# Node stage of a graph layer: trailing record rows zeroed by 13 fixed transfers, two stores of a tile made one

## The diff under test

It puts ytab and sctab into one tensor in memory, stored by one transfer for a tile, with a semaphore of its own beside that of qtab. The tiles of records that lie past the last possible bin end, whose place is known beforehand, are zeroed by 13 transfers of four tiles (512 rows, 528 KB), one ahead of each of the first 13 tiles of SyncE's loop, which is unrolled for 14 tiles. Each tile keeps one fill, that of its bin's last tile.

```diff
-        k.ytab = dram(k, "ytab", [NPAD, D], F32)
-        k.sctab = dram(k, "sctab", [NPAD, D], F32)
+        k.ysctab = dram(k, "ysctab", [2, NPAD, D], F32)
+        k.ytab, k.sctab = (k.ysctab[m:m + 1].rearrange("a n d -> (a n) d") for m in range(2))
...
-        stored = [Signal(sem(f"stored{j}"), 48, lead=1) for j in range(2)]
+        q_stored = [Signal(sem(f"q_stored{j}"), 16, lead=1) for j in range(2)]
+        stored = [Signal(sem(f"stored{j}"), 16, lead=1) for j in range(2)]
...
+        past_bins = range(-(-k.E // P) // CH, TILES // CH)
+        WITH = len(past_bins) + len(past_bins) % 2
+        assert WITH <= NT - 3
...
-                    sp.dma_start(k.qtab[bass.ds(n, 1), :, :].rearrange("a p d -> p (a d)"), qf[:, j, :]).then_inc(stored[j].sem, 16)
+                    sp.dma_start(k.qtab[bass.ds(n, 1), :, :].rearrange("a p d -> p (a d)"), qf[:, j, :]).then_inc(q_stored[j].sem, 16)
                     wait(sp, y_copied, n)
                     rows = bass.ds(n * P, P)
-                    sp.dma_start(k.ytab[rows, :], ysc[:, j, 0, :]).then_inc(stored[j].sem, 16)
-                    sp.dma_start(k.sctab[rows, :], ysc[:, j, 1, :]).then_inc(stored[j].sem, 16)
-                    fill(n, 0)
-                    fill(n, 1)
+                    sp.dma_start(k.ysctab[:, rows, :].rearrange("a p d -> p a d"), ysc[:, j]).then_inc(stored[j].sem, 16)
+                    fill(n)
...
+                chunks = k.rec.rearrange("(c p q) w -> c p q w", p=P, q=CH)
...
-                fill(NT, 1)
-                tiles(sp, tile)
+                for n in range(WITH):
+                    if n < len(past_bins):
+                        sp.dma_start(chunks[past_bins[n]], zer[:, :].unsqueeze(1).to_broadcast([P, CH, RW])).then_inc(filled, 16)
+                    tile(n, n % 2, n // 2, 2)
+                with sp.Fori(0, (NT - 3 - WITH) // 2) as i:
+                    for j in range(2):
+                        tile(i * 2 + (j + WITH), j, i + WITH // 2, 2)
+                for n in range(NT - 3, NT):
+                    tile(n, n % 2, n // 2, NT - 1 - n)
...
-                sp.wait_ge(filled, 16 * (2 * NT + 1))
+                sp.wait_ge(filled, 16 * (NT + len(past_bins)))
...
-                    dve.wait_ge(stored[j].sem, stored[j].of(turn - 1))
+                    dve.wait_ge(q_stored[j].sem, q_stored[j].of(turn - 1))
```

More of the change, by code:

```diff
@@ L272, in stage_nodes @@
         tile_f, past, bin_of, bin_n = sb("tile_f", [P, 8]), sb("past", [P, 8, NT]), sb("bin_of", [P, 8]), sb("bin_n", [P, 4, 8], I32)
-        count_f = sb("count_f", [P, NT + 1])
         petab, acttab = sb("petab", [P, 2, 8], I32), sb("acttab", [P, 2, 8], I32)
-        ends, ends_i, fill_at = sb("ends", [P, NT + 1, 2]), sb("ends_i", [P, NT + 1, 2], I32), sb("fill_at", [P, NT + 1, 4], I32)
+        ends, ends_i, fill_at = sb("ends", [P, NT]), sb("ends_i", [P, NT], I32), sb("fill_at", [P, NT, 2], I32)
         pT = [bank("pT0"), bank("pT1")]
@@ L342, in tile, with fill @@
                     wait(sp, q_feat, n)
-                    sp.dma_start(k.qtab[bass.ds(n, 1), :, :].rearrange("a p d -> p (a d)"), qf[:, j, :]).then_inc(stored[j].sem, 16)
+                    sp.dma_start(k.qtab[bass.ds(n, 1), :, :].rearrange("a p d -> p (a d)"), qf[:, j, :]).then_inc(q_stored[j].sem, 16)
                     wait(sp, y_copied, n)
                     rows = bass.ds(n * P, P)
-                    sp.dma_start(k.ytab[rows, :], ysc[:, j, 0, :]).then_inc(stored[j].sem, 16)
-                    sp.dma_start(k.sctab[rows, :], ysc[:, j, 1, :]).then_inc(stored[j].sem, 16)
-                    fill(n, 0)
-                    fill(n, 1)
-                def fill(n, which):
+                    sp.dma_start(k.ysctab[:, rows, :].rearrange("a p d -> p a d"), ysc[:, j]).then_inc(stored[j].sem, 16)
+                    fill(n)
+                def fill(n):
                     at = []
@@ L355, in fill @@
                         at.append(nc.values_load_multi_w_load_instructions(
-                            fill_at[0:1, bass.ds(n, 1), which + 2 * h:which + 2 * h + 1].rearrange("a b c -> a (b c)"),
+                            fill_at[0:1, bass.ds(n, 1), h:h + 1].rearrange("a b c -> a (b c)"),
                             engines=[mybir.EngineType.SP], min_val=0, max_val=most,
@@ L359, in fill @@
                     sp.dma_start(spots[bass.ds(at[0], P), bass.ds(at[1], RW)], zer[:, :]).then_inc(filled, 16)
-                for x in stored + xt_stored:
+                for x in stored + q_stored + xt_stored:
                     x.credit(sp)
                 spots = k.rec.rearrange("(n q) w -> n (q w)", q=CH)
+                chunks = k.rec.rearrange("(c p q) w -> c p q w", p=P, q=CH)
                 sp.wait_ge(tabs_ready, 1)
@@ L366, in _ @@
                 sp.wait_ge(memsets, 2)
-                fill(NT, 1)
-                tiles(sp, tile)
-                for x in (stored, xt_stored):
+                for n in range(WITH):
[7 more added lines that the diff above has]
+                    tile(n, n % 2, n // 2, NT - 1 - n)
+                for x in (stored, q_stored, xt_stored):
                     wait(sp, x[0], NT // 2)
@@ L422, in _ @@
                 nc.vector.tensor_scalar(halves[:, :], count_i[:, :], -1.0, 0.5, ALU.mult, ALU.add).then_inc(halved, 1)
-                nc.vector.tensor_copy(count_f[:, :], count_i[:, :])
                 nc.vector.tensor_copy(pos[:, :], ind[:, 1, :])
@@ L519, in places @@
                                             end[:, :].unsqueeze(1).to_broadcast([P, 8, NT]), ALU.is_ge)
-                    nc.vector.tensor_scalar_add(ends[:, 0:NT, 0], end[:, :], -1.0)
-                    nc.vector.memset(ends[:, NT, 0:1], 0.0)
-                    nc.vector.tensor_scalar(ends[:, :, 1], count_f[:, :], end[:, NT - 1:NT], None, ALU.add)
+                    nc.vector.tensor_scalar_add(ends[:, :], end[:, :], -1.0)
                     link(nc.vector.tensor_tensor(full[:, :], end[:, :], full[:, :], ALU.subtract))
                     nc.vector.tensor_reduce(out=bin_of[:, :], in_=past[:, :, :], op=ALU.add, axis=AX)
-                    nc.vector.tensor_copy(ends_i[:, :, :], ends[:, :, :])
+                    nc.vector.tensor_copy(ends_i[:, :], ends[:, :])
                     link(nc.vector.tensor_scalar(full[:, :], full[:, :], float(P), -1.0, ALU.mult, ALU.add))
@@ L530, in places @@
                     nc.vector.tensor_scalar(bin_n[:, 3, :], bin_of[:, :], -1.0, 0.0, ALU.add, ALU.max)
-                    nc.vector.tensor_scalar(fill_at[:, :, 0:2], ends_i[:, :, :], 2, 7, ALU.arith_shift_right, ALU.logical_shift_left)
-                    link(nc.vector.tensor_scalar(ends_i[:, :, :], ends_i[:, :, :], CH - 1, None, ALU.bitwise_and))
-                    nc.vector.tensor_scalar(fill_at[:, :, 2:4], ends_i[:, :, :], float(RW), None, ALU.mult)
+                    nc.vector.tensor_scalar(fill_at[:, :, 0], ends_i[:, :], 2, 7, ALU.arith_shift_right, ALU.logical_shift_left)
+                    link(nc.vector.tensor_scalar(ends_i[:, :], ends_i[:, :], CH - 1, None, ALU.bitwise_and))
+                    nc.vector.tensor_scalar(fill_at[:, :, 1], ends_i[:, :], float(RW), None, ALU.mult)
                     def quads(h):
```

## The program it belongs to

```python
xn = _layernorm(x, axis=-1)
# graph convolution: node products, then gathered by edge and summed by edge source
sc_s = xs @ wsc_s * inv;  sc_v = einsum('nud,uv->nvd', xv, wsc_v) * inv   # kept per node
ys = xs @ w1_s * inv;     yv = einsum('nud,uv->nvd', xv, w1_v) * inv      # gathered: ys[dst], yv[dst]
ns = segment_sum(mid_s, src);  nv = segment_sum(mid_v, src)
# linear attention: q, K, V of every node, KV summed over the nodes
Q = elu(q) + 1;  K = elu(k) + 1;  KV = einsum('nshd,nshv->nhdv', K, v)
```

## Baseline

| what | value |
|---|---|
| time, median of 3 runs | 3299.11 us (3293.15 to 3300.22) |
| profiled execution | 3287.93 us, span 3286.2 us |
| node stage's loop over tiles | from about 79 to 334 us |
| granted TensorE clock, 80 to 320 us | 1.00 |
| VectorE busy, 160 to 200 us | 35.66 of 40 us |
| TensorE busy, 160 to 200 us | 33.73 of 40 us |
| DMA share, 160 to 200 us | 0.44, at 149 GB/s |

### Its profile

One profiled execution on the slowest core, in us unless ns is written; L12 is line 12 of the kernel. 1 busy time (PEld: TensorE's weight loads), 2 busy tenths in 40 slices (PEclk: granted clock), 3 DMA queues, 4 the chain that ended last, 5 costly groups with the idle time before them and its releaser, 6 DMA issues. The chain is left out here.

```text
span 3286.2 us, 59426 instructions
## 1 busy us (share of the span) xinstructions
PE 2788.8 (85%) x11626; PEld 1638.4 (50%) x11627; DVE 2295.5 (70%) x7709; ACT 1826.4 (56%) x4317; POOL 1990.0 (61%) x1957
## 2 busy tenths in 40 slices
PE   0888699999999999788988888888887954999997
PEld 0777465565556555433333333333332854566564
DVE  3888677777777777488988988888886864223222
ACT  6444455555555555477777777777775232322222
POOL 4344477777777777577777777777774225233232
PEclk9999899989999999899999999999999755999998
DMA  7444233333333333365666666666667142222210
GB/s 188 147 152 154 99 129 124 126 127 125 127 127 127 126 125 127 120 190 192 198 194 200 199 197 192 199 202 197 192 196 140 59 152 92 63 62 74 94 62 9
DMA packets 239409, 460.33 MB, mean 140 GB/s; under 512 B 54390, under 2 KB 153994, under 8 KB 239096
## 3 DMA queue, kind: packets, MB, share of 16 engines
q0 software_dynamic: 88240, 239.90, 22.6%
q1 hardware_dynamic: 149510, 218.82, 20.9%
q10 hardware_dynamic: 1600, 0.92, 0.1%
HBM read 291.03 MB, written 175.17 MB: 142 GB/s over the span
## 5 line engine op out<-in xcount | busy, mean ns | idle before, releaser
L1047 POOL DMA_INDIRECT s_y<-ytab,s_w x832 | 871.3, 1047 | 266.2 <-issue 236.9
L1170 PE MATMUL s_pO<-s_msg,s_eq 128*128 128x512 f32 x1664 | 907.8, 628 | 144.3 <-DVE s_msg L1141 110.7
L783 POOL DMA_INDIRECT rec<-e_rec,e_place x784 | 759.8, 969 | 265.1 <-issue 205.9
L1092 ACT COPY sums<-s_pO x832 | 481.8, 579 | 283.1 <-PE s_pO L1170 267.6
L1170 PEld LDWEIGHTS s_pO<-s_msg,s_eq 128*128 128x128 f32 x1664 | 296.2, 194 | 547.4 <-issue 533.2
L1131 DVE TENSOR_TENSOR s_ev<-s_y,s_w 128x384 f32<-128x384 f32 x416 | 229.6, 552 | 153.0 <-DMA s_y<-ytab,s_w 136.0
L1166 PE MATMUL s_pO<-s_zero_b 128*128 128x512 bf16 x832 | 321.9, 387 | 0.0
L948 PE MATMUL e_pW<-e_fc,e_h 64*128 64x256 f32 x1568 | 297.6, 459 | 2.7 <-DVE e_rec L877 2.7
L1073 ACT ACTIVATE s_eq<-iota,s_w 128x128 f32<-128x128 f32 x832 | 288.1, 396 | 9.8 <-DMA s_w<-rec 9.8
L876 DVE TENSOR_SCALAR e_rec<-e_pW,e_shb 128x128 f32<-128x128 f32 x392 | 136.1, 347 | 220.2 <-PE e_pW L948 219.2
L2089 PE MATMUL x_pH<-x_xT,x_w 128*128 128x489 f32 (+1 forms) x512 | 221.5, 592 | 19.3 <-ACT x_hid L1993 18.4
(11 more groups left out here) (309 smaller groups left out, 5016.2 us busy)
## 6 DMA issues: line engine op xcount, KB each, us to landing
s_w<-rec SPq DMA_DIRECT2D x208, 528.0 KB
s_y<-ytab,s_w POOLq DMA_INDIRECT x832
rec<-n_zer SPq DMA_DIRECT2D x99, 132.0 KB, 1.7
rec<-e_rec,e_place POOLq DMA_INDIRECT x784
buf<-e_zeros SPq DMA_DIRECT2D x48, 172.0 KB
x_w<-in_L_ffn_w SPq DMA_DIRECT2D x16, 512.0 KB, 5.1
x_w<-in_L_ffn_w SPq DMA_DIRECT2D x8, 1024.0 KB, 7.2
x_xb<-buf SPq DMA_DIRECT2D x8, 952.0 KB
```

The costliest lines, as they stand in the source:

```text
L783: pool.indirect_dma_start(k.rec, bass.IndirectOffsetOnAxis(ap=place[:, j, g:g + 1], axis=0), rec[:, j, g, :], None).then_inc(sent[j].sem, 16)
L1047: pool.indirect_dma_start(y[:, s_, :], None, k.ytab, bass.IndirectOffsetOnAxis(ap=w[:, c_, q, D + 1:D + 2].bitcast(I32), axis=0)).then_inc ...
L1092: nc.scalar.copy(k.sums[:, bass.ds(to, CNT)], pO[:, bass.ds(at, CNT)]).then_inc(kept.sem, 1)
L1170: nc.tensor.matmul(pO[:, bass.ds(at[q], CNT)], eq[:, m % 4, g % 2, :], msg[:, m % 4, g % 2, 0:8, :].rearrange("p a c -> p (a c)"), start=F ...
```

## Measured

| kernel | time, median (range), runs | next stage starts | mean distance of VectorE's tiles |
|---|---|---|---|
| before | 3296.93 us (3293.15 to 3301.22), 7 | 344.71 us | 5.17 us |
| after | 3279.13 us (3267.52 to 3292.09), 7 | 328.46 us | 4.83 us |

What follows compares the result with a forecast made beforehand. The prediction took SyncE's issue queue to bound the node loop; 47 periods going from 5.17 to 4.88 us give 13.7 us less, later stages untouched, so 3299 less 14 is 3285 us, range 3277 to 3293.

Steps and rivals of the forecast that it cites:

- Main cause: Node stage loop: SyncE's issue queue, never free, issues xtab every 5.1 us, so VectorE slows to SyncE's pace.
- The step from the pace to the sum: Node stage: L480's 47 periods, mean 5.17 us, fall to 4.88 us, which makes 13.7 us less.
- The step on SyncE's remaining load: Node loop after the change: SyncE needs about 3 us a tile, perhaps 1 us more in the first 13; VectorE 4.85.
- The two terms behind the 3 us: SyncE's time per node tile: some 1.8 us go with one fill and 0.4 us with one store.
- The strongest counter-case: First 13 node tiles: 528 KB transfers delay stores, over 1 us each, rest gains nothing, about 3312 us; chance of slower 0.03.

## Review

### Why the prediction was right, and where its sizes were off

**Main cause.** Before the change the loop over node tiles ran at the pace at which SyncE could issue. In one tile SyncE issued six transfers and made four register loads, and needed 5.2 us; its queue never waited for anything. VectorE, which in that kernel needs 4.88 us a tile where SyncE does not hold it (its first four distances are 4.80 to 4.95 us), was held by the late store of xtab (8.7 us in 35 tiles). The change takes two issues and two register loads from every tile. After it VectorE's tiles come every 4.83 us, SyncE waits 1.31 us a tile for VectorE, and the next stage starts at 328.46 in place of 344.71 us: 16.25 us, where the medians of the whole kernel differ by 17.8 us.

**What shows that it is issue time and not traffic.** In the changed kernel eight more register loads a tile on SyncE, no byte moved more, made the distance of VectorE's tiles 5.83 to 6.11 us and the kernel 1.79% slower than before the change. The other way, in the kernel before a fill cut from 132 KB to 8 KB with all issues kept left the distance at 5.2 us, although the DMA engines were then no busier than in the changed kernel (0.40 against 0.39). The merged store alone, with every byte and fill in place, brought the next stage from 344.7 to 332.7 us. In short: take time from SyncE and the loop speeds up, until VectorE's own distance is reached; give time to SyncE in the changed kernel and nothing happens until its 4.83 us, and from there the loop slows with it.

The Trainium skill, Perfetto Trace Analysis, section Optimizing DMA Performance, lists the issuing engine's queue, solid with DMA slices, as one way of being bound by DMA, apart from the DMA engines themselves. The traces agree only in part: the DMA engines were busy 0.44 of the time before the change and were not the limit, but the queue that was is not solid with slices. Its six issues of 0.33 to 0.40 us cover 2.1 of the 5.2 us of a tile, and most of the rest lies ahead of the two fills, where the register loads are made. The Trainium skill adds there that large descriptors are what matters in that case; here rows of 64 bytes in place of 1056 changed nothing, and the number of issues and loads was what counted.

**The step from the pace to the sum.** The prediction took 4.88 us for VectorE's own distance, from the first tiles before, and so 13.7 us. Measured after the change it is 4.83 us, and (5.172 - 4.829) x 47 = 16.1 us. The 4.88 us was right for the kernel before: with the merged store alone, too, VectorE's tiles came every 4.82 and 4.95 us in turn while it waited for no store. What the sum put at nothing is that the change also shortens VectorE's own tile. The wait for SyncE accounts for about 13.5 us of the 16.1: VectorE's copy into xt started on average 0.20 us behind the end of the op ahead of it before the change, and 0.08 us ahead of that end after it. Another 2.2 us were idle time ahead of the op that makes qf: 0.15 and 0.25 us in turn before the change, 0.15 us in every tile after it. That part does not go with SyncE's pace. It is 0.15 and 0.25 us in all three kernels in which VectorE waits there for one semaphore that qtab's store shares with those of the node products (before, merged store alone, narrow fill), and 0.15 us in all five in which qtab's store has its own, with eight more loads as well, where SyncE is slow again. The separate semaphore is thus the likely cause, but no run has it without the new fills, so this is not shown.

**The step on SyncE's remaining load.** The prediction said about 3 us a tile, and about 1 us more with a 528 KB transfer. In the later loop SyncE waits 1.50 us a tile, so it needs 4.83 - 1.50 = 3.3 us. The two terms behind the 3 us were both a little too large: 1.8 us for a fill, read from a stretch that also held sctab's issue, and 0.4 us for the store, where the merged store alone took only 0.25 us off SyncE's tile. In the first tiles it needs 4.66 us and not 4: there it is late from the start and catches up, and its 528 KB transfers are issued at 92.34, 97.02, 101.68 and 106.34 us. Two, four and eight more register loads bring these tiles to about 5.3, 5.9 and 7.2 us, which is what 0.32 to 0.34 us a load on top of 4.66 us gives. So the loop stayed at 4.83 us there, as forecast, but with 0.17 us to spare and not with 0.8; that this small room was enough was luck.

**The strongest counter-case**, that the traffic of the 528 KB transfers would hold up the stores behind them and stretch 13 tiles by over 1 us each, did not occur: the first tiles are 4.81 to 4.84 us apart. The DMA engines had room: from 90 to 150 us they were busy 0.71 of the time at 244 GB/s.

**The step that the parts' gains do not add.** The prediction did not say it; the runs do. The merged store alone gave 12.0 us, the new fills (with qtab's own semaphore) alone 15.0 us (a single late tile took 1.1 us from that), and both 16.25 us. Once SyncE is under VectorE's own distance, what more is taken from it is worth nothing.

**What stays open.** The profiled execution of the changed kernel is only 8.8 us shorter than that of the kernel before (3277.4 against 3286.2), though its next stage starts 16.25 us earlier; from the first instruction of the sum stage to that of the routing stage it took 1287.6 us against 1279.6. With eight more loads, which has the merged table in memory, the same stretch took 1289.4 us, and with the narrow fill, which has the two separate ones, 1279.2 us. In the four other profiled executions, all with the merged table, it took 1321.8 to 1345.9 us. Whether the table's new place costs some us in the gathers, or the stretch only varies by as much, no run here tells. The seven timed runs of the changed kernel lie further apart (24.6 us) than those of the kernel before (8.1 us).

### What to carry to other kernels

A queue that only issues transfers can set the pace of a loop although its issues cover less than half of a tile and the DMA engines are more than half idle: the sign is an issue queue with no waits, whose distance from tile to tile is the loop's period, and a compute engine that stands idle a few tenths of a us for a store from two tiles ago. Count issues and register loads there, not bytes; merge stores and put what has a fixed place at a fixed address. What such a change can bring ends where the next engine's own time per tile begins, so read that time from tiles in which it waits for none of the transfers, and read it again after the change, which may have moved it too: here it fell from 4.88 to 4.83 us.

### What the runs showed of the hardware that was not expected

Register loads for an address cost much less when several are made in a row. With the two that an address needs, the fill's issue starts 1.65 us behind ysctab's; with four it is 2.30 or 2.43 us in turn, with six 2.94 us (184.89 to 187.83) and with ten 4.21 us (202.55 to 206.76), so that one more load costs about 0.32 us, half of what the first two seem to cost each. The Trainium skill, DMA: Bandwidth & Descriptors, section Latency and other measured facts, gives about 600 ns as the floor of a `tensor_load`. Taken for the loads made here, that agrees with the first two, 1.27 us from the end of ysctab's issue to the fill, and not with those behind them.

The issue of a 512-row transfer takes 0.57 us on SyncE, against 0.35 us for the 128-row fill ahead of it, and the issue right behind it, xtab's, takes 0.62 us, against 0.43 us in the 14th tile, whose code is unrolled alike but has no such transfer. The next one, qtab's, takes 0.33 to 0.88 us, the longer the sooner it follows; ysctab's takes 0.45 us either way (0.43 in the 14th tile). How wide the rows are made no difference: in the kernel before two fills took 1.77 and 1.87 us whether the second moved 132 or 8 KB.
